# Expert results weighted per tile and added in DRAM by accumulating scatters

## What was changed

The rows of `h2_scr` become 258 floats wide: the normed row, the gate row `gb` of its batch, and the token's two weights. The gather brings all three into a ring of six buffers. VectorE picks the weight that belongs to each slot and writes the tile's result out of PSUM multiplied with weight and gate (ScalarE did that copy). The rows after attention are stored to `acc_scr` in DRAM, and each scatter adds its rows there; empty slots go to 128 spare rows. Since two tiles may hold the same token, each scatter waits until the one before has landed. At the end two DMAs copy `acc_scr` to the output. The weights are computed in two parts, the load of the experts is issued ahead of the last batch's store of `h2`, and the reloading and summing at the end is dropped.

```diff
-    h2_scr = nc.dram_tensor("h2_scr", [TOKENS, D], F32, kind="Internal").ap()
-
-    y_scr = nc.dram_tensor("y_scr", [TOP * TOKENS + MAX_TILES * P, D], F32, kind="Internal").ap()
+    ROW = 2 * D + TOP
+    h2_scr = nc.dram_tensor("h2_scr", [TOKENS, ROW], F32, kind="Internal").ap()
+
+    acc_scr = nc.dram_tensor("acc_scr", [TOKENS + P, D], F32, kind="Internal").ap()
...
+        def store_weights(eng, t0, t1):
+
+            eng.dma_start(h2_scr[t0 * P:t1 * P, 2 * D:ROW].rearrange("(t p) k -> p t k", p=P), top_w[:, t0:t1, :])\
+                .then_inc(s_weights_stored, 16)
+
+        def copy_half(eng, half):
+
+            rows = slice(half * TOKENS // 2, (half + 1) * TOKENS // 2)
+            eng.dma_start(out_rows[rows, :].rearrange("(p r) d -> p (r d)", p=P),
+                          acc_scr[rows, :].rearrange("(p r) d -> p (r d)", p=P)).then_inc(s_stored, 16)
...
+                    if g == 2 and kind == TAIL:
+                        load_experts()
+                        sp.wait_ge(s_top_weights, 1)
+                        store_weights(sp, 0, EARLY)
...
+                        sp.dma_start(per_token_rows(b - 1, D, 2 * D),
+                                     mod_row(b - 1, GB).rearrange("p (o d) -> p o d", o=1).broadcast_to([P, NT, D]))\
+                            .then_inc(s_gates_stored, 16)
+                        apart(sp, met(b))
+                        sp.wait_ge(s_x1_done, met(b))
+                        sp.dma_start(acc_scr[bass.ds((b - 1) * SEQ, SEQ), :].rearrange("(t p) d -> p t d", p=P),
+                                     tokens(x_all, b - 1)).then_inc(s_x1_stored, 16)
...
-            for b in range(BATCH):
-                for k in range(TOP):
-                    sp.dma_start(res[b][:, k], y_rows[b][:, k]).then_inc(s_results_in[b], 16)
-            sp.wait_ge(s_stored, BATCH * 16)
+            sp.wait_ge(s_y_stored, MAX_TILES * 16)
+            copy_half(sp, 0)
+            sp.wait_ge(s_stored, 2 * 16)
...
             def gather(j, par):
 
                 pool.wait_ge(s_x_mm, met(j - 1))
-                pool.indirect_dma_start(out=x_tile[:, par, :], out_offset=None, in_=h2_scr,
+                pool.wait_ge(s_y_out, met(j - RING + 1))
+                pool.indirect_dma_start(out=x_tile[:, j % RING, :], out_offset=None, in_=h2_scr,
                                         in_offset=bass.IndirectOffsetOnAxis(ap=token_i[:, j:j + 1], axis=0))\
                     .then_inc(s_tile_in[par], 16)
 
             def scatter(j, par):
 
                 pool.wait_ge(s_y_out, j + 1)
-                pool.indirect_dma_start(out=y_scr, in_=y_sb[:, par, :], in_offset=None,
-                                        out_offset=bass.IndirectOffsetOnAxis(ap=pair_i[:, j:j + 1], axis=0))\
-                    .then_inc(s_y_stored[par], 16)
+                pool.wait_ge(s_y_stored, j * 16)
+                pool.indirect_dma_start(out=acc_scr, in_=y_sb[:, par, :], in_offset=None,
+                                        out_offset=bass.IndirectOffsetOnAxis(ap=pair_i[:, j:j + 1], axis=0),
+                                        compute_op=ALU.add).then_inc(s_y_stored, 16)
...
-            def y_out(j, par, stored):
-                act.wait_ge(s_y_mm, j + 1)
-                act.wait_ge(s_y_stored[par], stored * 16)
-                act.copy(y_sb[:, par, :], y_ps[par]).then_inc(s_y_out, 1)
...
+            act.wait_ge(s_y_stored, MAX_TILES * 16)
+            copy_half(act, 1)
...
+            def pick(j, par, at):
+
+                dve.wait_ge(s_tile_in[par], tile_count(j, par))
+                dve.tensor_tensor(slot_w[:, par:par + 1], x_tile[:, at, 2 * D:2 * D + 1], is_first[:, bass.ds(j, 1)],
+                                  ALU.mult).then_inc(s_picked, 1)
+                dve.wait_ge(s_picked, 2 * j + 1)
+                dve.scalar_tensor_tensor(slot_w[:, par:par + 1], x_tile[:, at, 2 * D + 1:ROW],
+                                         is_second[:, bass.ds(j, 1)], slot_w[:, par:par + 1], ALU.mult, ALU.add)\
+                    .then_inc(s_picked, 1)
+
+            def y_out(j, par, at):
+                dve.wait_ge(s_y_mm, j + 1)
+                dve.wait_ge(s_picked, 2 * j + 2)
+                dve.wait_ge(s_y_stored, met((j - 1) * 16))
+                dve.scalar_tensor_tensor(y_sb[:, par, :], y_ps[par], slot_w[:, par:par + 1], x_tile[:, at, D:2 * D],
+                                         ALU.mult, ALU.mult).then_inc(s_y_out, 1)
+
...
             def two_tiles(i, at, last=False):
                 gate_up(2 * i + 1, 1)
                 if not last:
                     w0_copy(2 * i + 3, 1)
+                y_out(2 * i, 0, at)
+                pick(2 * i + 1, 1, at + 1)
                 gate_up(2 * i + 2, 0)
                 if not last:
                     w0_copy(2 * i + 4, 0)
...
+                y_out(2 * i + 1, 1, at + 1)
+                pick(2 * i + 2, 0, (at + 2) % RING)
```

More of the change, by code:

```diff
@@ L72, in adaln_block @@
     TOKENS = BATCH * SEQ
-    h2_scr = nc.dram_tensor("h2_scr", [TOKENS, D], F32, kind="Internal").ap()
-    y_scr = nc.dram_tensor("y_scr", [TOP * TOKENS + MAX_TILES * P, D], F32, kind="Internal").ap()
-    y_rows = y_scr[0:TOP * TOKENS, :].rearrange("(k b t p) d -> b p k t d", k=TOP, b=BATCH, t=NT)
+    ROW = 2 * D + TOP
+    h2_scr = nc.dram_tensor("h2_scr", [TOKENS, ROW], F32, kind="Internal").ap()
+    acc_scr = nc.dram_tensor("acc_scr", [TOKENS + P, D], F32, kind="Internal").ap()
     with ExitStack() as ctx:
@@ L126, in adaln_block @@
         w0_sb, w1_sb, w2_sb = (experts[:, i, :] for i in range(3))
-        RES = TOP * NT * D
-        res = [rep[:, 2 * b * RES:2 * (b + 1) * RES].bitcast(F32).rearrange("p (k t d) -> p k t d", k=TOP, t=NT)
-               for b in range(BATCH)]
         QUAD = 4
@@ L177, in adaln_block @@
         taken[0] = 0
-        x_tile, x_t = part(2, D), part(2, P)
+        RING = 6
+        x_tile, x_t = part(RING, ROW), part(2, P)
         w_now = rep[:, 3 * E * F * 2:3 * E * F * 2 + 2 * TOP * F * 2].bitcast(F32)\
@@ L213, in adaln_block @@
         gap_exp = sb("gap_exp", [P, TILES])
-        top_w = sb("top_w", [P, TOP, TILES])
+        top_w = sb("top_w", [P, TILES, TOP])
+        is_first, is_second = (sb(n, [P, MAX_TILES]) for n in ("is_first", "is_second"))
+        slot_w = sb("slot_w", [P, 2])
         pv_sb = sb("pv_sb", [P, SEQ])
@@ L326, in adaln_block @@
         s_y_out = sem("y_out")
[L327 to L332, removed]
+        s_y_stored = sem("y_stored")
+        s_x1_stored = sem("x1_stored")
+        s_gates_stored = sem("gates_stored")
+        s_spare_stored = sem("spare_stored")
+        s_weights_stored = sem("weights_stored")
+        s_picks_known = sem("picks_known")
+        s_picked = sem("picked")
         s_stored = sem("stored")
@@ L378, in tokens, with tile_count @@
             return t[:, bass.ds(b * NT * D, NT * D)].rearrange("p (t d) -> p t d", t=NT)
+        def tile_count(j, par):
+            return (j - par) // 2 * 16 + 16 if isinstance(j, int) else (j - par) * 8 + 16
+        def store_weights(eng, t0, t1):
[5 more added lines that the diff above has]
+                          acc_scr[rows, :].rearrange("(p r) d -> p (r d)", p=P)).then_inc(s_stored, 16)
         block = ctx.enter_context(nc.Block())
@@ L440, in _, with load_experts, per_token_rows @@
             mod_rest(2 * MOD, BATCH * MOD, s_mod_rest_in)
+            sp.wait_ge(s_const_made, 14)
+            sp.dma_start(acc_scr[TOKENS:, :], ident[:, :]).then_inc(s_spare_stored, 16)
+            def load_experts():
+                sp.wait_ge(s_t_mm, BATCH * GROUPS * NTU)
+                sp.dma_start(w0_sb.rearrange("p (e f) -> p e f", e=E), w0.rearrange("e d f -> d e f"))\
+                    .then_inc(s_experts_in, 16)
+                sp.dma_start(w1_sb.rearrange("p (e f) -> p e f", e=E), w1.rearrange("e d f -> d e f"))\
+                    .then_inc(s_experts_in, 16)
+                sp.dma_start(w2_sb.rearrange("p (e c d) -> p e c d", e=E, c=FC),
+                             w2.rearrange("e (c p) d -> p e c d", p=P)).then_inc(s_experts_in, 16)
+            def per_token_rows(b, c0, c1):
+                return h2_scr[bass.ds(b * SEQ, SEQ), c0:c1].rearrange("(t p) d -> p t d", p=P)
             def batch(b, par, kind):
@@ L461, in batch @@
                     if g == 3 and kind != FIRST:
+                        if isinstance(b, int) and b == 1:
+                            sp.wait_ge(s_mod_near_in, 16)
+                            sp.wait_ge(s_mod_rest_in, 16)
+                        sp.dma_start(per_token_rows(b - 1, D, 2 * D),
[5 more added lines that the diff above has]
+                                     tokens(x_all, b - 1)).then_inc(s_x1_stored, 16)
                         apart(sp, met(b))
                         sp.wait_ge(s_ln_h["ln2"], met(b))
-                        sp.dma_start(h2_scr[bass.ds((b - 1) * SEQ, SEQ), :].rearrange("(t p) d -> p t d", p=P),
-                                     h2[:, :, :]).then_inc(s_h2_stored, 16)
```

(86 more changed lines are left out.)

## What the kernel has to compute

```python
h = _layernorm(x) * (1 + cb) + sb
logits = h @ gate_kernel                          # [4096, 8]
weights, selected = top_k(logits, 2)
weights = softmax(weights)
y[t, k] = (silu(h[t] @ w0[e]) * (h[t] @ w1[e])) @ wo[e]   # e = selected[t, k]
out = x + gb * (weights[t, 0] * y[t, 0] + weights[t, 1] * y[t, 1])
```

## The kernel as it stood

| what | value |
|---|---|
| median of 3 executions | 694.01 us (686.18 to 694.92) |
| the profiled execution | 686.26 us, its span 684.2 us |
| TensorE matmul busy | 573.7 us, 84% of the span |
| VectorE busy | 433.0 us, 63% |
| ScalarE busy | 359.3 us, 53% |
| GpSimd busy | 262.9 us, 38% |
| 71 gathers on GpSimd (line 608) | 71.7 us, 1009 ns each |
| 71 scatters on GpSimd (line 615) | 70.2 us, 989 ns each |

### One profiled run, no edit

How to read it: one execution, slowest core, us unless ns; L and a number is a source line. 1 busy time by engine, 2 the same in 40 slices (tenths; PEclk the granted TensorE clock), 3 DMA queues, 4 the chain that set the end, 5 groups by cost and what they waited for, 6 DMA issues and landing times. The chain is left out here.

```text
span 684.2 us, 16628 instructions
## 1 busy us (share of the span) xinstructions
PE 573.7 (84%) x4860; PEld 410.5 (60%) x4861; DVE 433.0 (63%) x1656; ACT 359.3 (53%) x805; POOL 262.9 (38%) x379
## 2 busy tenths in 40 slices
PE   4379999999979989989899983479999999999910
PEld 1125455555445545545555442479999999999910
DVE  7786879769777659787777665724444444444338
ACT  1025665746655646656566550335555555555533
POOL 5040233314322313333221301046777777767610
PEclk9657999999998979999999996679999999999965
DMA  5576043061340440440520004811111111111266
GB/s 163 163 233 149 7 117 87 27 152 30 86 121 4 90 98 19 104 100 15 138 55 3 17 2 125 260 28 47 49 47 46 46 46 46 46 46 46 42 184 197
DMA packets 38923, 56.10 MB, mean 82 GB/s; under 512 B 7096, under 2 KB 30648, under 8 KB 37728
## 3 DMA queue, kind: packets, MB, share of 16 engines
q1 hardware_dynamic: 30096, 43.95, 24.4%
q0 software_dynamic: 4544, 9.32, 4.5%
q10 hardware_dynamic: 4224, 2.10, 1.0%
HBM read 39.79 MB, written 15.16 MB: 80 GB/s over the span
## 5 line engine op out<-in xcount | busy, mean ns | idle before, releaser
L949 DVE CUSTOM_DVE_ANT_0 masked_s<-s_ps,mask_s 128x256 bf16<-128x256 f32 (+3 forms) x512 | 224.0, 486 | 77.5 <-PE s_ps L1193 68.3
L667 ACT ACTIVATE work<-t_ps 128x512 f32<-128x512 f32 (+2 forms) x384 | 192.0, 529 | 135.8 <-PE t_ps L1209 132.2
L1207 PE MATMUL t_ps<-rep 75*128 75x256 bf16 (+3 forms) x512 | 145.7, 311 | 24.4 <-DMA rep<-max_t 11.4
L1193 PE MATMUL s_ps<-rep 72*128 72x256 bf16 (+3 forms) x512 | 138.0, 316 | 13.1 <-issue 10.5
L1092 DVE TENSOR_TENSOR work<-s_ps,work 128x512 f32<-128x512 f32 x71 | 49.1, 692 | 111.0 <-PE s_ps L1364 111.0
L1209 PE MATMUL t_ps<-mask_t,ident_b 128*128 128x128 bf16 x512 | 104.7, 223 | 0.0
L608 POOL DMA_INDIRECT work<-h_scr,token_i x71 | 71.7, 1009 | 65.0 <-issue 28.1
L1207 PEld LDWEIGHTS t_ps<-rep 75*128 75x128 bf16 x512 | 49.9, 100 | 71.8 <-ACT work L667 37.3
L615 POOL DMA_INDIRECT y_scr<-work,pair_i x71 | 70.2, 989 | 27.9 <-ACT work L728 23.4
L1364 PE MATMUL t_ps<-work,rep 128*128 128x128 f32 x568 | 78.7, 282 | 0.9 <-ACT work L718 0.5
L1364 PE MATMUL s_ps<-work,rep 128*128 128x128 f32 x568 | 75.9, 277 | 0.0
(11 more groups left out here) (195 smaller groups left out, 755.8 us busy)
## 6 DMA issues: line engine op xcount, KB each, us to landing
rep<-q_scr SPq DMA_DIRECT2D x21, 384.0 KB
rep<-k_scr SPq DMA_DIRECT2D x7, 1152.0 KB
rep<-in_L_ffn_w SPq DMA_DIRECT2D x2, 2048.0 KB, 12.8
rep<-y_scr SPq DMA_DIRECT2D x16, 256.0 KB, 5.1
q_scr<-split_area SPq DMA_DIRECT2D x24, 128.0 KB, 2.4
k_scr<-split_area SPq DMA_DIRECT2D x24, 128.0 KB, 8.3
mod_rows<-mod_scr SPq DMA_DIRECT2D x1, 2304.0 KB, 8.5
h_scr<-h SPq DMA_DIRECT2D x8, 256.0 KB, 2.5
```

The costliest lines, as they stand in the source:

```text
L667: act.activation(probs[:, slot, heads[0]:heads[-1] + 1, KT_AT[kt]:KT_AT[kt] + KT_W[kt]], t_ps[u % T_BANKS][:, 0, 0:len(heads) * KT_W[kt]] ...
L949: ins = dve.tensor_tensor_reduce(masked_s[:, u % S_BANKS, i * w:(i + 1) * w], s_ps[u % S_BANKS][:, 0, i * w:(i + 1) * w], mask_s[:, SEQ - ...
L1193: ins = pe.matmul(at, q_rep[par][0:PROD, hd, qt * P:(qt + 1) * P], k_rep[par][0:PROD, hd, 0:w], start=True, stop=True)
L1207: pe.matmul(at, k_rep[par][0:ROWS, hd, kt * P:(kt + 1) * P], q_rep[par][0:ROWS, hd, kt * P:SEQ], start=True, stop=True)
```

## Timing with the edit

The edit cost 12.0% of the run time.

The kernel after the change takes 766.91 us (765.47 to 769.96, 4 executions) against 690.77 us of the kernel before in the same measurement: a ratio of 1.120, 95% interval 1.115 to 1.125. It is 76 us slower; 708 us with a range to 745 had been forecast. In the two profiled executions the span grew from 684.2 to 765.7 us, by 81.5.

What follows compares the result with a forecast made beforehand. The prediction took TensorE, at 2.82 us a tile, to bound the expert stage before, and the scatters' round trip after. 694 us, plus 30 in the loop, minus 16 in the tail, gave 708 us, range 674 to 745.

Steps and rivals of the forecast that it cites:

- a loop of wake-up, issue and landing: Expert stage: each scatter waits for the one before to land, a round trip longer than TensorE's 2.82 us step.
- The size of that loop: Expert stage: 3.25 us a tile, 0.43 above TensorE's step, so 70 steps add 30 us.
- First term, the landing: Scatter in the expert loop: 2.2 us to land, plus at least 0.4 us for reading its destination in DRAM.
- Second term, the wake-up: GpSimd in the expert loop: starts a scatter 0.34 us after what it waits for, read from ScalarE's copy.
- The prediction's rival: Expert loop: round trip stays under 2.82 us, TensorE keeps the step, only the tail counts: 678 us; no own chance given.
- VectorE's added operations: Expert loop: three small operations more per tile fit in VectorE's idle time; no cost put on them.
- The tail: After the last scatter's landing: 28.7 us of reloading, weighting, adding, storing give way to a 13 us copy, gaining 16.
- Ahead of the loop: Before the expert loop: no difference over 3 us, with experts loaded earlier but small weight stores queued behind them.

## Review

### Why the prediction missed the size

The main cause of the outcome is the chain that the change closes on GpSimd: each scatter may start only when the one before has landed, and with an accumulating scatter that round trip takes 4.13 us (3.33 to land, 0.80 until the next one starts), while TensorE needs 2.79 us a tile. 71 tiles one behind the other cost 97 us. With plain scatters to rows of their own and without the wait, which leaves out the summing and keeps all else of the change, the kernel took 668.0 us instead of 766.9, at a step of 2.78 us, 0.973 of the kernel before.

The chain follows from the adding. The Trainium skill, "DMA: Bandwidth & Descriptors", section "Rules for kernel authors", states of an accumulating DMA that it "reads its destination and writes it later", with nothing holding the bytes in between, and asks to wait for the earlier DMA's semaphore. No run here shows an addition lost, since every kernel that added to shared rows kept the wait.

Point by point:

- That TensorE bound the loop before, and that the wait closes a loop of wake-up, issue and landing which becomes longer than TensorE's step: right, and the direction with it.
- The size of that loop, forecast as 3.25 us a tile and 30 us in all, is the step that failed; it measured 4.13 us in most steps, 4.18 on average (two slips of 1.0 and 1.5 us included), and 97 us. Two terms of the sum were too small, the landing by 0.42 us and the wake-up by 0.46.
- First term, the landing: 2.2 us plus at least 0.4 for reading the destination; the 3.25 leaves another 0.31 for the wider gathers in the same queue, a size that no row gave, so 2.91 in all. It measured 3.33. The prediction took the issue on GpSimd as unchanged; with the adding it takes 1.59 us instead of 0.99, and some 0.5 us more come after the issue. The wider gathers are not the reason: beside them, plain scatters in the same chain landed after 2.3 us. Their step was 3.14 us and the time 694 us: the adding is worth 1.04 us a tile, 73 us.
- Second term, the wake-up: 0.34 us was read where a scatter waited for ScalarE's copy and carried that wait itself. It measured 0.80. The change gave the scatter a second wait, and the one that is met last, for the landing, stood as an instruction of its own ahead of the scatter. The Trainium skill, "Perfetto Trace Analysis", section "Identifying Dependency Chains", says that instructions waiting on multiple engines may have "EventSemaphore instructions inserted prior to the instruction"; the trace agrees, with an `EVENT_SEMAPHORE` of GpSimd's sequencer at that wait's line, after which 0.76 us pass before the scatter starts. With the two waits exchanged and nothing else, 0.24 us passed from VectorE's start on the same landing to the scatter, instead of 0.77, and the kernel took 723.0 us, 44 us less. The explanation that the handing over of an indirect DMA to GpSimd overlaps with a wait on the DMA itself, but not with a separate wait ahead of it, fits both kernels, and also the one with exchanged waits and plain scatters, where 0.76 to 0.82 us passed after a separate wait for VectorE's result. The runs show that it matters which wait is the separate one; what GpSimd does in that time they do not show.
- The prediction's rival, that the round trip stays under 2.82 us and the time becomes 678 us, is what happens with plain scatters and exchanged waits: 2.83 us a step and 673 us. With the adding the round trip is 3.59 us even then.
- VectorE's added operations and the wider gathers fit into idle time: right, as the step of 2.78 us without chain and adding shows.
- The tail: a gain of 16 us was forecast, 19.7 came. The copy of 2 MB within DRAM was put at 13 us; its two halves, on two queues, landed after 8.1 and 8.6 us. The 12.8 us that stood for it were the middle of 10.3 and 15.2, of two loads of 2 MB each that were issued within 0.6 us and were under way together.
- Ahead of the loop, no difference over 3 us: the first gather came at 447.6 us instead of 445.1. The kernels of the experiments, with nearly the same code ahead of the loop, had it between 445.3 and 449.6, so this is not put down to the change.

In sum, by the profiled executions: 97.2 us lost in the loop, 1.1 in the last landing, 2.9 ahead of the first scatter, 19.7 won in the tail: 81.5 us.

### What to carry to other kernels

When a change makes a DMA wait for the one before, the price is the whole round trip, from the issue to the landing and on to the next start, against the step of the engine that binds. Below it the chain is all but free (2.83 us a step with plain scatters and exchanged waits, 2.78 without the chain); above it the excess counts once per tile. Read the landing time for the very form of transfer that is used, and the issue time too: with two accumulators the chain was broken, and GpSimd's 3.18 us of issues a tile bound the loop next. And where an instruction on GpSimd has two waits, let it carry the one that is met last, here by writing it first: the order of two lines was worth 44 us.

### What the runs showed of the hardware

- An indirect scatter of 128 rows of 512 B that adds to its destination in DRAM lands 3.3 us after its issue, with one such scatter under way at a time; a plain one lands after 2.2 to 2.3; GpSimd is busy 1.59 us with issuing it, against 0.99. All scatters and gathers together moved the same 14.04 MB in 13632 packets with the adding and in 5680 without.
- Between the landing that a separate wait looked for and the start of the indirect DMA behind it on GpSimd passed 0.80 us, for adding and plain scatters alike, and 0.76 to 0.82 us after a separate wait for a result of VectorE. With the wait for the landing carried by the DMA itself it was some 0.25 us.
- 2 MB copied within DRAM by two DMAs on two queues landed after 8.1 and 8.6 us.
